# Graph attention in items of 512 rows and a second run for the 255 rows left, with joined ScalarE operations and other shares for the engines

### What is the reference?

```python
# N = 3327 nodes, D = 128; Wq, Wk, Wv are [1024, 128]; adj is added twice (spatial and edge encoding)
n, d = x.shape
h = Wq.shape[0] // d                       # 8
q = (x @ Wq.T).reshape(d, n, h)            # 128 "heads" of width 8
k = (x @ Wk.T).reshape(d, n, h)
v = (x @ Wv.T).reshape(d, n, h)
a = jnp.einsum('dnh,dmh->dnm', q, k) * d ** -0.5
a = a + adj + adj
a = jax.nn.softmax(a, axis=2)
out = jnp.einsum('dnm,dmh->dnh', a, v).reshape(n, h * d) @ Wo.T
x = layernorm(x + out)
# three more layers follow: cosine attention, two graph convolutions, a nearest-neighbour graph
```

### What was edited?

Two plans take the place of one set of constants, and `turn_adjacency` and `attention` are run once for each. The first plan has 6 chunks of 512 rows in 4 pieces of 128; the second has one chunk for the last 255 rows, in 2 pieces. Rings have 18 buffers. The first plan has 10 tiles A, 3 D and 13 B (before 10, 7 and 9); the second has 2 A, 10 D and 14 B. Where a list writes two tiles as `6-7`, one instruction takes both.

```diff
-PIECES = 4
-ROWS = 119
-TILE_KINDS = "ADABDBBDAADAAABABDBBBBDDAA"
-DVE_ORDER = """
-    G0:1 M0:0 D1:2 M1:0 D4:2 M2:0 M3:0 D7:2 M4:0 M5:0 M6:0 D10:2 M7:0 M8:0 M9:0 M10:0 D17:2 M11:0 M12:0 M13:0
-    D22:2 M14:0 D23:2 M15:0"""
-ACT_ORDER = """
-    X23:3 X21:3 E0:2 E2:2 X1:2 C3:2 C5:2 X4:2 C6:2 X3:2 E8:2 X5:2 X7:2 X6:2 E9:2 E11:2 O0:3 X10:2 E12:2 E13:2
-    C14:2 C16:2 E15:2 T0:1 X14:2 C18:2 X16:2 C19:2 X17:2 C20:2 C21:2 X18:2 X19:2 X22:2 X20:2 E24:2 E25:2"""
-POOL_ORDER = """
-    V0:1 B3:2 B5:2 B6:2 B14:2 B16:2 B18:2 B19:2 B20:2 B21:2"""
-RING = 14
+ROWS = 128
+FULL = Plan(
+    "a", first_row=0, rows=ROWS * (RT - 2), pieces=4, ring=18,
+    kinds="AABBABBBAADABBDDABBBABBABA",
...
+    dve="""
+    G0:1 M0:0 M1:0 M2:0 M3:0 M4:0 M5:0 M6:0 D10:2 M7:0 M8:0 D14:2 D15:2 M9:0 M10:0 M11:0 M12:0 M13:0 M14:0
+    M15:0""",
+    act="""
+    E25:3 X21:3 X22:3 E0-1:2 X24:3 C2:2 C3:2 E4:2 O0:3 C5:2 C6-7:2 X2:2 E8:2 X3:2 E9:2 X5:2 E11:2 C12:2
+    X10:2 C13:2 X6-7:2 X14:2 X15:2 C17:2 E16:2 X12-13:2 C18:2 C19:2 E20:2 X17:2 T0:1 C21:2 C22:2 X18-19:2
+    C24:2 E23:2""",
+    pool="""
+    B24:3 V0:1 B2:2 B3:2 B5:2 B6-7:2 B12:2 B13:2 B17:2 B18:2 B19:2 B21:2 B22:2""")
+REST = Plan(
+    "b", first_row=ROWS * (RT - 2), rows=N - ROWS * (RT - 2), pieces=2, ring=18,
+    kinds="DDBBDBBDBBBADBDBBDBBBDBDAD",
...
+    dve="""
+    G0:1 D0:2 D1:2 M0:0 D4:2 D7:2 M1:0 M2:0 D12:2 D14:2 M3:0 M4:0 D17:2 M5:0 D21:2 M6:0 D23:2 M7:0 D25:2""",
+    act="""
+    X22-23:3 X25:3 C2:2 X0-1:2 C3:2 C5:2 O0:3 X4:2 C6:2 C8:2 X2-3:2 C9-10:2 E11:2 X5-6:2 C13:2 X7-8:2 X12:2
+    C15-16:2 X9-10:2 X13-14:2 C18:2 C19:2 X17:2 C20:2 X15-16:2 C22:2 X18:2 X19:2 E24:2 T0:1 X20-21:2""",
+    pool="""
+    V0:1 B2:2 B3:2 B5:2 B6:2 B8:2 B9-10:2 B13:2 B15-16:2 B18:2 B19:2 B20:2 B22:2""")
...
             def raise_psum(item, w):
-                n = width(tile_of(w))
-                ring_free(act, item, w)
-                act.wait_ge(*turned_until(item, w))
-                act.activation(probs_t[0:n, w % RING, :], turn[0:n, SLOTS.index(("Q", w)) % TURNS, 0:CROWS], ACT.Exp,
-                               scale=2.0).then_inc(freed["A"], 1)
+                tiles = moved_as[w]
+                ring_free(act, item, tiles)
+                act.wait_ge(*turned_until(item, tiles[-1]))
+                act.activation(ring_of(tiles), turn_of(tiles), ACT.Exp, scale=2.0).then_inc(freed["A"], 1)
...
-    stage(nc, turn_adjacency, adj, adj_split, adj_turned)
-    stage(nc, attention, adj, adj_split, adj_turned, q_planes, k_planes, v_tiles, sum_planes)
+    for plan, adj_split, adj_turned in adj_parts:
+        stage(nc, turn_adjacency, plan, adj, adj_split, adj_turned)
+    for plan, adj_split, adj_turned in adj_parts:
+        stage(nc, attention, plan, adj, adj_split, adj_turned, q_planes, k_planes, v_tiles, sum_planes)
```

More of the change, by code:

```diff
@@ L374 @@
[L374 to L382, removed]
-def ordered(text):
-    return [(word[0], int(word[1:].split(":")[0]), int(word.split(":")[1])) for word in text.split()]
-def turn_adjacency(nc, sem, adj, adj_split, adj_turned):
+SIDE = 64
@@ new lines, with together, __init__, tile_of @@
+HALF = WIDE // 2
+UNITS = 4
+PIECE = HALF // UNITS
+PRODUCTS = 4 * C
+SHIFTS = ((32, 64), (64, 96))
+PRODUCT_ROWS = (0, 96)
+PAIRS = RT // 2
+LAGS = 3
+FIRST = 4
+TURNS = 3
+assert UNITS * PIECE == HALF and RT % 2 == 0
+def ordered(text):
+    return [(word[0], int(word[1:].split(":")[0].split("-")[0]), int(word.split(":")[1])) for word in text.split()]
+def together(text, kinds):
+    return [[int(w) for w in word[1:].split(":")[0].split("-")] for word in text.split() if word[0] in kinds]
+class Plan:
+    def __init__(self, tag, first_row, rows, pieces, ring, kinds, pe, dve, act, pool):
+        self.tag, self.first_row, self.rows, self.pieces, self.ring, self.kinds = tag, first_row, rows, pieces, ring, kinds
+        self.crows = pieces * ROWS
+        self.chunks = -(-rows // self.crows)
+        self.last_piece = rows - ROWS * (self.chunks * pieces - 1)
+        self.in_psum = [w for w in range(RT) if kinds[w] == "A"]
+        self.beside = [w for w in range(RT) if kinds[w] != "A"]
+        self.split_tiles = len(self.in_psum) // 2
+        assert [w % 2 for w in self.in_psum].count(0) == [w % 2 for w in self.in_psum].count(1) == self.split_tiles
+        self.pe, self.dve, self.act, self.pool = ordered(pe), ordered(dve), ordered(act), ordered(pool)
+        self.moved_as = {tiles[0]: tiles for tiles in together(act, "EC") + together(dve, "D")}
+        self.raised_as = {tiles[0]: tiles for tiles in together(act, "X")}
+        self.ended = [i for kind, i, _ in sorted(self.act, key=lambda op: op[2]) if kind == "X"]
+        self.slots = [(kind, i) for kind, i, _ in self.pe if kind in "QS"]
+        assert len(self.slots) % TURNS == 0
+    def tile_of(self, w):
+        same = [x for x in self.in_psum + self.beside if x % 2 == w % 2]
+        return same.index(w) + (w % 2) * HALF_TILES
+    def place_in_psum(self, w):
+        return w % 2 * self.split_tiles + self.tile_of(w) % HALF_TILES
@@ L392, in turn_adjacency @@
+def turn_adjacency(nc, sem, plan, adj, adj_split, adj_turned):
+    SPLIT_TILES, PIECES, CHUNKS, tag = plan.split_tiles, plan.pieces, plan.chunks, plan.tag
     BLOCK_TILES = [side * HALF_TILES + k for side in range(2) for k in range(SPLIT_TILES)]
-    WHOLE_TILES = [tile_of(w) for w in BESIDE]
+    WHOLE_TILES = [plan.tile_of(w) for w in plan.beside]
     BANK_B, BANK_F, RING_T = 2, 4, 4
@@ L407, in turn_adjacency @@
[L407 to L413, removed]
@@ new lines, in turn_adjacency @@
+        ident_made, padded = sem(f"t{tag}_ident_made"), sem(f"t{tag}_padded")
+        loaded = [sem(f"t{tag}_loaded{i}") for i in range(2)]
+        stored = [sem(f"t{tag}_stored{i}") for i in range(2)]
+        high_made, rest_made = sem(f"t{tag}_high_made"), sem(f"t{tag}_rest_made")
+        middle_made, low_made = sem(f"t{tag}_middle_made"), sem(f"t{tag}_low_made")
+        blocks_turned, whole_turned = sem(f"t{tag}_blocks_turned"), sem(f"t{tag}_whole_turned")
+        blocks_taken = [sem(f"t{tag}_blocks_taken_even"), sem(f"t{tag}_blocks_taken_odd")]
@@ L444, in pieces @@
                 body(i, i % 2, 0, i)
-            with eng.Fori(1, CHUNKS) as chunk:
-                for j in range(PIECES):
-                    body(chunk * PIECES + j, j % 2, chunk, j)
+            if CHUNKS > 1:
+                with eng.Fori(1, CHUNKS) as chunk:
+                    for j in range(PIECES):
+                        body(chunk * PIECES + j, j % 2, chunk, j)
         @block.sync
@@ L493, in load @@
                     pool.sem_inc(passed_pool, 1)
-                pool.dma_start(whole[0:n, p, 0:N], adj[bass.ds(chunk * CROWS + j * ROWS, n)]).then_inc(loaded[p], 16)
+                pool.dma_start(whole[0:n, p, 0:N], adj[bass.ds(chunk * plan.crows + (plan.first_row + j * ROWS), n)]).then_inc(loaded[p], 16)
             def subtract(i, p):
@@ L505, in _ @@
             for i in range(2):
-                load(i, i, 0, i)
+                load(i, i, 0, i, plan.last_piece if i == CHUNKS * PIECES - 1 else ROWS)
+            if CHUNKS == 1 and PIECES == 2:
+                for i in range(2):
+                    subtract(i, i)
+                return
             for i in range(2):
@@ L579, in _, with attention @@
             pieces(dve, body)
[L586 to L595, removed]
-RING = 14
[L597 to L604, removed]
+def attention(nc, sem, plan, adj, adj_split, adj_turned, q_planes, k_planes, v_tiles, sum_planes):
+    tag, PIECES, CHUNKS, CROWS, RING = plan.tag, plan.pieces, plan.chunks, plan.crows, plan.ring
+    TILE_KINDS, IN_PSUM, BESIDE, SPLIT_TILES = plan.kinds, plan.in_psum, plan.beside, plan.split_tiles
+    ENDED, SLOTS, tile_of = plan.ended, plan.slots, plan.tile_of
+    moved_as, raised_as = plan.moved_as, plan.raised_as
+    moved_by = {w: tiles[0] for tiles in moved_as.values() for w in tiles}
+    raised_by = {w: tiles[0] for tiles in raised_as.values() for w in tiles}
+    STEPS, NU, HALF_ROWS = CHUNKS * HEADS, PIECES * UNITS, CROWS // 2
     with ExitStack() as ctx:
@@ L619, in attention @@
[L619 to L645, removed]
@@ L646, in attention @@
-        stored = [sem(f"a_stored{i}") for i in range(2)]
-        scored, unit_done, max_ready = sem("a_scored"), sem("a_unit_done"), sem("a_max_ready")
-        shift_split, shift_turned, shift_taken = sem("a_shift_split"), sem("a_shift_turned"), sem("a_shift_taken")
-        turned = {"A": sem("a_added_pe"), "D": sem("a_turned_dve"), "B": sem("a_turned_act")}
-        freed = {"A": sem("a_raised_psum"), "D": sem("a_added_dve"), "B": sem("a_copied_act")}
-        added_pool, raised = sem("a_added_pool"), sem("a_raised")
@@ L653, in attention @@
-        multiplied, acc_taken = sem("a_multiplied"), sem("a_acc_taken")
-        passed_dve, passed_pool, passed_sp = sem("a_passed_dve"), sem("a_passed_pool"), sem("a_passed_sp")
+        adj_t = sb(f"{tag}_adj_t", [128, PIECES, 2 * SPLIT_TILES * BLOCKS, ROWS], bf16)
```

(134 more changed lines are left out.)

107 lines of the change are left out of this document (49 added, 58 removed).

### Where does the old version spend its time?

The page is one execution under the profiler, slowest core; times in us unless marked ns, Lnnn a source line. Parts: engine busy times, 40 slices in busy tenths (PEclk is TensorE's granted clock), DMA queues, the critical chain, the costliest instruction groups (busy, mean ns, idle before and its releaser), DMA issues. The chain is left out here.

```text
span 22867.1 us, 726330 instructions
## 1 busy us (share of the span) xinstructions
PE 19568.3 (86%) x202096; PEld 9575.3 (42%) x202096; DVE 19205.2 (84%) x37705; ACT 18552.1 (81%) x35698; POOL 10445.0 (46%) x11851
## 2 busy tenths in 40 slices
PE   4499998999989999899989999899998999866844
PEld 1344443444434444344434444344443444445724
DVE  1399998999989999899989999899998999875172
ACT  1299998999989998899989999899998999854342
POOL 1155554555545555555545555455554555400000
PEclk6599999999999999999999999999999999988967
DMA  6811112111121112211121111211112111222433
GB/s 176 201 61 61 61 61 79 61 61 61 61 78 61 61 61 68 72 61 61 61 79 61 61 61 61 79 61 61 61 61 79 61 61 61 83 80 98 149 129 113
DMA packets 907304, 1762.99 MB, mean 77 GB/s; under 512 B 237899, under 2 KB 757394, under 8 KB 873394
## 3 DMA queue, kind: packets, MB, share of 16 engines
q1 hardware_dynamic: 903017, 1715.67, 23.8%
q0 software_dynamic: 4032, 44.28, 0.8%
HBM read 1546.23 MB, written 213.00 MB: 77 GB/s over the span
## 5 line engine op out<-in xcount | busy, mean ns | idle before, releaser
L1029 DVE CUSTOM_DVE_ANT_1 a_unused<-a_score,a_adj 119x832 bf16<-119x832 f32 x14336 | 14199.2, 1019 | 1104.6 <-PE a_score L923 889.3
L892 POOL TENSOR_TENSOR a_probs_t<-a_probs_t,a_adj_f 128x476 f32<-128x476 f32 x8064 | 9498.7, 1207 | 7256.2 <-ACT a_probs_t L1083 7256.0
L1091 ACT ACTIVATE a_probs_t<-a_probs_t 128x476 f32<-128x476 f32 (+1 forms) x14336 | 8166.7, 603 | 228.2 <-DVE a_probs_t L1048 65.3
L923 PE MATMUL a_score<-a_k_max,a_q_max 64*119 64x416 f32 x28672 | 7057.3, 416 | 758.2 <-DVE a_unit_max L1029 569.1
L945 PE MATMUL a_turn<-a_q,a_k 64*128 64x476 f32 (+1 forms) x23296 | 6459.4, 438 | 739.0 <-ACT a_q L1098 378.8
L974 PE MATMUL a_acc<-a_probs_t,a_v 128*9 128x238 f32 x93184 | 6159.3, 366 | 32.8 <-ACT a_probs_t L1091 5.2
L1075 ACT ACTIVATE a_probs_t<-a_turn 128x476 f32<-128x476 f32 x8960 | 4770.3, 563 | 1023.5 <-PE a_turn L956 779.8
L945 PEld LDWEIGHTS a_turn<-a_q,a_k 64*128 64x128 f32 (+1 forms) x23296 | 3223.4, 184 | 4005.5 <-ACT a_probs_t L1075 1570.2
L1083 ACT ACTIVATE a_probs_t<-a_turn 128x476 f32<-128x476 f32 x8064 | 4383.6, 569 | 367.1 <-PE a_turn L945 246.1
L1048 DVE TENSOR_TENSOR a_probs_t<-a_turn,a_adj_f 128x476 f32<-128x476 f32 (+1 forms) x6272 | 4071.3, 649 | 170.2 <-PE a_turn L945 147.8
L923 PEld LDWEIGHTS a_score<-a_k_max,a_q_max 64*119 64x119 f32 x28672 | 2842.8, 177 | 3116.7 <-DVE a_unit_max L1029 1849.2
(11 more groups left out here) (219 smaller groups left out, 8172.1 us busy)
## 6 DMA issues: line engine op xcount, KB each, us to landing
a_k_max<-k_planes SPq DMA_DIRECT2D x1792, 208.0 KB
a_k<-k_planes SPq DMA_DIRECT2D x1792, 208.0 KB
a_v<-v_tiles SPq DMA_DIRECT2D x896, 117.0 KB, 10.6
hop_rows_in<-in_adj_dram SPq DMA_DIRECT2D x50, 1663.5 KB
a_q_max<-q_planes SPq DMA_DIRECT2D x3584, 14.9 KB
a_q<-q_planes SPq DMA_DIRECT2D x3584, 14.9 KB
a_q_max<-q_planes SPq DMA_DIRECT2D x1792, 29.8 KB
a_q<-q_planes SPq DMA_DIRECT2D x1792, 29.8 KB
```

The costliest lines, as they stand in the source:

```text
L892: pool.tensor_tensor(probs_t[0:n, w % RING, :], probs_t[0:n, w % RING, :], adj_f[0:n, BESIDE.index(w), :], ALU.add).then_inc(added_pool, 1)
L923: mm = pe.matmul(score[k % 2][0:ROWS, side, 0:PIECE], q_max[p][rows, j * ROWS:j * ROWS + ROWS], k_max[p][rows, u * PIECE:u * PIECE + PIECE ...
L1029: dve.tensor_tensor_reduce(out=unused[0:ROWS, k % 2], in0=score[k % 2][0:ROWS, :, 0:PIECE], in1=adj_rows[0:ROWS, j].rearrange("q (s n) -> ...
L1091: act.activation(probs_t[0:n, w % RING, :], probs_t[0:n, w % RING, :], ACT.Exp, scale=2.0) \
```

### How long did it take before?

| | before |
|---|---|
| median of 3 runs | 22895.2 us (22878.69 to 22902.52) |
| profiled execution, time | 22868.73 us |
| profiled execution, span | 22867.1 us |
| TensorE (PE) busy | 19568.3 us, 86% |
| VectorE (DVE) busy | 19205.2 us, 84% |
| ScalarE (ACT) busy | 18552.1 us, 81% |
| GpSimd (POOL) busy | 10445.0 us, 46% |
| mean granted TensorE clock | 0.946 |

### What was expected?

ScalarE was taken to bound the attention stage: 768 x 21.9 + 128 x 12.9 is 18,470 us against 18,370 before, the saved chunk switch paying for the second run; net about 105 us more, 23,000 us, range 22,480 to 23,560.

### Faster or slower?

Run time went down by 1.6%.

| | before | after |
|---|---|---|
| median | 22893.95 us (22878.69 to 22902.52) | 22532.73 us (22522.94 to 22537.06) |
| ratio, 95% interval | | 0.9842 (0.9825 to 0.9859) |
| profiled execution, span | 22867.1 us | 22535.4 us |

A forecast was written before the change was run, and what follows sets the result against it.

The forecast's parts named there:

- ScalarE becomes the longest engine, with 20.7 us of work in a full step: Attention stage: the limit passes from VectorE at 135 us a head to ScalarE at 136; ScalarE's full step is 20.7 us.
- About the same idle share as VectorE had: Attention steps: ScalarE as the limit idles about as VectorE did (95% busy), giving 21.9 us a full step.
- Giving VectorE's tiles to GpSimd loads ScalarE and relieves VectorE: Attention stage, per head: ScalarE rises from 126 to 136 us, VectorE falls from 135 to 114; GpSimd stays behind ScalarE.
- 12.9 us for a short step: Second run's 128 steps: about 11.6 us of ScalarE work, 12.9 us a step with idle time.
- One chunk switch fewer pays for the second run: Attention stage: one switch between chunks less, about 70 us, pays for filling and draining the second run.
- The prediction's strongest case for a faster kernel: Attention steps: ScalarE runs almost back to back, 21.3 and 12.2 us a step, kernel near 22,450 us; chance of faster 0.41.

### Why was the prediction wrong?

The prediction was 23,000 us, 105 more than before; the kernel took 361 less. A full step is one of the 768 steps of 512 rows in the first run, a short step one of the 128 steps of 255 rows in the second. The direction failed through one step, the idle share of the engine that becomes the longest; a second, the length of the short step, was off by two thirds as much to the other side. That the forecast still came within 470 us is luck: the two errors offset each other.

**Main cause.** The kernel is faster because 512 rows take a step of 20.73 us where 476 took 20.53. Over 768 steps that is 1.35 us less a step than pro rata (22.08 us), about 1,040 us; the short run for the last 255 rows gives most of it back, with 17.57 us a step against 11.0 pro rata, about 840 us over 128 steps. Two things keep the full step short. The longer chunks cost less than their rows: with the old order and shares in the first run and only the rows changed, the step was 21.17 us and the kernel 22,838 us, 50 us better than before. That fits VectorE's 16 instructions for the greatest scores, its largest work, which take the same 1020 ns on 128 rows as on 119; no run took them apart from the rest. And the new shares relieve VectorE, so that ScalarE runs at 99.7% busy, and the instructions that take two tiles shorten its stream: these, with the new order, bring the other 305 us.

- **ScalarE becomes the longest engine, with 20.7 us of work in a full step: right.** The step is 20.73 us. That ScalarE's work sets it was shown by adding to it: with its five two-tile instructions a step written as ten (and one of GpSimd, which was 81% busy, as two) the kernel took 22,821 us and the step 0.41 us more, 0.08 us for each further instruction, about what was counted (0.07). The Trainium skill, in "ScalarE: Activation LUTs", section "What ACT_TABLE_LOAD costs", gives 186 ns and 0.833 ns a column for an instruction with immediate scale and bias, and says that instructions back to back overlap by about 93 ns. An estimate from that page is 93 ns for each further instruction; this case measured about 80.
- **About the same idle share as VectorE had: this is the step that failed.** About 95% busy was carried over from VectorE to ScalarE, which gave 21.9 us; measured were 99.7% and 20.73 us, or 895 us over 768 steps. In this kernel the idle share came with the way the engines were coupled, and not with being the longest. Before, three engines stood at 93 to 95% and none was full. With four tiles given back to VectorE and the two-tile instructions kept, the same three stood at 93 to 96% again, the step was 21.07 us and the kernel 22,753 us, although ScalarE had less to do. With VectorE at 84% ScalarE no longer waits. That VectorE and TensorE hand scores and maxima to and fro through two buffers, which would explain why those two never fill, fits the waits in the trace; no run took it apart.
- **Giving VectorE's tiles to GpSimd loads ScalarE and relieves VectorE: right, and worth little alone.** Without two-tile instructions the new shares bring 17 us (22,838 to 22,821), without the new shares those instructions bring 85 (22,838 to 22,753), together 305; the kernel of 22,838 us also has the old order of the lists and 14 buffers. GpSimd stayed behind ScalarE, at 82%. Nothing of the gain could be put down to the ring of 18 buffers: with 14 the kernel took 22,549 us.
- **12.9 us for a short step: mis-sized, 17.57 measured, 598 us over 128 steps.** The sum's own parts do not give 12.9: its 11.6 us of ScalarE work at 95% would be 12.2. The engines need about that: with each key load of the short run written as two loads of 16 rows, the same bytes, its step was 12.5 us and the kernel took 21,894 us; with half of each of those loads left out, 12.0 us with ScalarE 99% busy. What the sum lacked is a term for transfers. The key loads, four of 208 KB a step, do not shrink with the rows: with the rest, two short steps moved 2.23 MB in a stream without a gap, at 64 GB/s, and TensorE waited on average 4.1 us in each step for the transfer. TensorE's granted clock averaged 0.73 there: from 18,411 us on, where one such wait ended, it was 0.50 for 10 us, the lower of its two levels (1.2 and 2.4 GHz), and then 1.00 up to the end of the next wait; with two loads the average was 0.99. What the lower clock adds by itself was not taken apart from the loads.
- **One chunk switch fewer pays for the second run: about right.** The attention stage runs from its first scores at 1,071 us to 19,925 before and from 977 to 19,594 after. Less the steps (896 x 20.525, and 768 x 20.735 with 128 x 17.57) 464 us are left before and 443 after, 21 less. Not counted was that the stage begins 94 us earlier. The stage ahead of it stores a turned piece of 128 rows of the adjacency every 11.7 us (24 of them, and two for the short run), where it stored 28 pieces of 119 rows, one every 14.6 us; why a piece became quicker was not taken apart.

In sum: 102 us more for the steps, less 895, plus 598, less 22 (20.525 for 20.5 us a step before), less 21 and 94, is 332 us less, and so much do the two profiled executions differ.

The prediction's strongest case for a faster kernel, ScalarE almost back to back at 21.3 us a full and 12.2 us a short step, had the cause, and its 22,450 us lay near the result. That nearness is luck too: the full step was 0.57 us too long and the short one 5.4 us too short. That ScalarE would idle as VectorE did, once it was the longest, rested on no row.

### What carries over to other kernels?

Where three engines stand at 93 to 95% and none is full, as here, they may be waiting for one another. Take work from one (here VectorE) until another (here ScalarE) runs without a gap, and then shorten that one's stream; here each of the two alone brought little, 17 and 85 us of 305. Don't carry an idle share from one engine to another. When items are made smaller, list the transfers that don't shrink with them, and compare their time with the new step, by the rate that the same transfers had in the trace of before: at 61 GB/s the 1.1 MB of a short step are 18 us, an estimate that lies well above the 12.9 forecast and near the 17.57 measured.

### What did the runs show of the hardware?

While loads ran that repeat 16 rows twice by their source pattern, the stream of the short run moved mostly 45 to 65 GB/s with one to two tenths of the 16 transfer engines busy; the same bytes as two loads of 16 rows came in bursts of 155 to 211 GB/s, with five to seven tenths busy. The Trainium skill, in "DMA: Bandwidth & Descriptors", section "Rules for kernel authors", says that an outermost dimension of size c below 16, such as a leading broadcast of c copies, confines a transfer to at most c engines. The trace agrees: two of sixteen are 0.125, and its slices show one to two tenths. The full steps of before and after use the same form, at 61 GB/s on average, and there the stream fits into the step with about 2 us to spare: for about so long the rate falls to 21 GB/s or less in each step.

A busy share of 98% need not be a limit. TensorE was busy 98.5% of the full step after, and 98.6% when five ScalarE instructions were added and the step grew by 0.41 us, with the same work for TensorE: its records seem to stretch with the waits inside them.
